# A graph network kernel: GpSimd prepares the next group of four scatters in the middle of the present one

### What does this kernel compute?

```python
edge_index = jnp.stack([src, dst])
x = _layernorm(x + gat(x, edge_index, edge_attr_4, ...))        # attention, softmax over edges of a node
x = _layernorm(x + gcn(x, edge_index, edge_weight, ...))        # two convolutions, 256 hidden
x = _layernorm(x + sage(x, edge_index, edge_weight, ...))
# the last layer swaps the two ends: it sums by src, not by dst
support = x @ weight
messages = support[dst] * edge_weight[:, None]
x = _layernorm(x + segment_sum(messages, src, 3125) + bias)
```

### Which lines change?

In both places the two small steps of a group (copies of the row numbers and of the records; in the front end the addition of the logits and the copy of the slots) are now issued between the second and the third scatter of the group before. Their waits move with them. The first group's steps stand ahead of everything.

```diff
     def program(pool):
-        def group(g, h, again):
+        def stage(g, h, again):
             at = g * SC_EACH + (first + h) * SC_EACH
             if again:
 
                 pool.wait_ge(landed[h], g * (SC_EACH * 8))
             pool.tensor_copy(row[:, h, :], col(slots, at, SC_EACH))
             pool.tensor_copy(rec[:, h, :, :], col(records, at, SC_EACH)).then_inc(staged, 1)
+
+        def send(g, h, following=None):
             pool.wait_ge(staged, g + (h + 1))
             pool.sem_inc(issued, 1)
             for n in range(SC_EACH):
+                if following is not None and n == SC_EACH // 2:
+                    stage(*following)
                 pool.indirect_dma_start(table, bass.IndirectOffsetOnAxis(row[:, h, n:n + 1], 0),
                                         rec[:, h, n, :], None).then_inc(landed[h], 16)
 
         assert groups % 2 == 0
-        for h in range(2):
-            group(0, h, False)
+        stage(0, 0, False)
+        send(0, 0, (0, 1, False))
         if groups > 2:
-            with pool.Fori(1, groups // 2) as i:
-                for h in range(2):
-                    group(i * 2, h, True)
+            send(0, 1, (2, 0, True))
+            if groups > 4:
+                with pool.Fori(1, groups // 2 - 1) as i:
+                    send(i * 2, 0, (i * 2, 1, True))
+                    send(i * 2, 1, (i * 2 + 2, 0, True))
+            send(groups - 2, 0, (groups - 2, 1, True))
+        send(groups - 2, 1)
         for h in range(2):
             pool.wait_ge(landed[h], groups // 2 * SC_EACH * 16)
```

```diff
-                    for g in range(GROUPS):
+                    def ready(g):
+
                         here = slice(g * G, (g + 1) * G)
                         pool.wait_ge(logit_summed, g + 1)
                         pool.tensor_tensor(records[:, here, R_EA:R_EA + HEADS], src_logit[:, g % 4, :, :],
                                            edge_logit[:, here, :], ALU.add).then_inc(logit_ready, 1)
                         pool.wait_ge(slotted, g + 1)
                         pool.tensor_copy(dst_slots[:, here], slot_d[:, g % 4, :]).then_inc(numbered, 1)
+
+                    ready(0)
+                    for g in range(GROUPS):
                         pool.wait_ge(logit_ready, g + 1)
                         pool.wait_ge(numbered, g + 1)
                         for j in range(g * G, (g + 1) * G):
+                            if j == g * G + G // 2 and g < GROUPS - 1:
+                                ready(g + 1)
                             sem = lanes.next(pool)
                             pool.indirect_dma_start(by_dst, bass.IndirectOffsetOnAxis(dst_slots[:, j:j + 1], 0),
                                                     records[:, j, :], None).then_inc(sem, 16)
```

### What does the profiler show before the change?

The page is one execution under the profiler, slowest core; times in us unless marked ns, Lnnn a source line. Parts: engine busy times, 40 slices in busy tenths (PEclk is TensorE's granted clock), DMA queues, the critical chain, the costliest instruction groups (busy, mean ns, idle before and its releaser), DMA issues. The chain is left out here.

```text
span 4620.5 us, 63817 instructions
## 1 busy us (share of the span) xinstructions
PE 3036.3 (66%) x11605; PEld 1663.8 (36%) x11606; DVE 2542.6 (55%) x4870; ACT 1759.4 (38%) x3973; POOL 2943.6 (64%) x3207
## 2 busy tenths in 40 slices
PE   6466665376777666555546555796777799677773
PEld 6344443144444343333323333342222244222221
DVE  9355554666666663344443444574566554555556
ACT  1111111266666553333323333344444433344444
POOL 8666666666666566666656666676666667566662
PEclk9677777589899885666655666798899999899986
DMA  3211110355555152222242222235666611456653
GB/s 100 73 45 61 47 58 18 113 168 164 164 166 161 53 148 88 87 88 87 87 133 86 87 88 87 73 77 157 172 174 177 173 56 40 141 173 177 173 168 123
DMA packets 207412, 520.84 MB, mean 113 GB/s; under 512 B 63334, under 2 KB 70638, under 8 KB 206892
## 3 DMA queue, kind: packets, MB, share of 16 engines
q0 software_dynamic: 157600, 413.73, 31.4%
q1 hardware_dynamic: 49714, 105.90, 7.1%
HBM read 475.94 MB, written 43.49 MB: 112 GB/s over the span
## 5 line engine op out<-in xcount | busy, mean ns | idle before, releaser
L1602 PE MATMUL g_part<-g_rows,g_hot 128*128 x3328 | 1569.6, 621 | 858.3 <-ACT g_rows L1523 518.0
L1578 DVE TENSOR_TENSOR k_acc<-k_acc,g_part 128x256 f32 (+1 forms) x1664 | 920.6, 553 | 1071.8 <-PE g_part L1602 361.1
L1602 PEld LDWEIGHTS g_part<-g_rows,g_hot 128*128 128x128 f32 x3328 | 761.9, 247 | 1665.8 <-issue 1594.4
L1523 ACT ACTIVATE g_rows<-g_rows,k_rec 128x256 f32<-128x256 f32 (+1 forms) x1176 | 664.6, 577 | 1108.5 <-PE g_part L1602 276.9
L1186 POOL DMA_INDIRECT at_rows<-h_table,at_index x392 | 393.6, 1004 | 245.4 <-ACTq L1212 129.2
L1543 POOL DMA_INDIRECT g_rows<-support,g_index x392 | 380.6, 971 | 222.5 <-issue 121.5
L1248 PE MATMUL at_part<-at_rows,at_hot 128*128 x832 | 398.9, 564 | 186.8 <-DVE at_hot_first L1262 69.5
L1543 POOL DMA_INDIRECT g_rows<-hidden_scaled,g_index x392 | 383.7, 979 | 216.4 <-issue 131.1
L1543 POOL DMA_INDIRECT g_rows<-x_scaled_w,g_index x392 | 383.5, 978 | 211.9 <-issue 126.3
L1543 POOL DMA_INDIRECT g_rows<-x,g_index x392 | 382.2, 975 | 212.4 <-issue 128.9
L639 POOL DMA_INDIRECT edges_by_dst<-fr_records,f_dst_slots x392 | 383.8, 979 | 167.5 <-issue 166.8
(11 more groups left out here) (409 smaller groups left out, 3715.5 us busy)
## 6 DMA issues: line engine op xcount, KB each, us to landing
f_rows<-low_rows SPq DMA_DIRECT2D x28, 896.0 KB
x<-n_out SPq DMA_DIRECT2D x50, 256.0 KB
f_x_in<-in_x SPq DMA_DIRECT2D x25, 256.0 KB
h_table<-f_h SPq DMA_DIRECT2D x25, 256.0 KB
gat_h_all<-h_table SPq DMA_DIRECT2D x5, 1280.0 KB
n_x<-in_x SPq DMA_DIRECT2D x25, 256.0 KB
n_x<-x SPq DMA_DIRECT2D x25, 256.0 KB
support<-k_acc SPq DMA_DIRECT2D x25, 256.0 KB
```

Of the source, the lines that this page charges most:

```text
L1523: act.activation(rows[:, n, :], rows[:, n, :], ACT.Copy, scale=col(rec[:, :, R_W], g * BT + (h * BT + n))).then_inc(weighed, 1)
L1578: dve.tensor_tensor(here, here, part[u % RING][:, 0:width].unsqueeze(1), ALU.add).then_inc(added, 1)
L1602: pe.matmul(part[u % RING][:, 0:width], hot[:, u % (2 * HOTS), :], rows[:, bass.ds(place[n], 1), :].rearrange("p o f -> p (o f)"), start=T ...
```

### What were the times without the change?

| | |
|---|---|
| time, median of 3 runs | 4623.43 us (4618.84 to 4632.12) |
| the profiled execution's own time | 4622.31 us |
| its span | 4620.5 us |
| TensorE busy | 3036.3 us (66%) |
| GpSimd busy | 2943.6 us (64%) |
| VectorE busy | 2542.6 us (55%) |
| ScalarE busy | 1759.4 us (38%) |
| scatters by destination (L639), 392 | 383.8 us busy, 167.5 us idle before them |
| scatters by source (L212), 392 | 425.0 us busy, 171.0 us idle before them |

### What did the forecast say?

The prediction counted GpSimd's saving only where GpSimd ends a stage, other engines setting the pace elsewhere. Gains of 10 + 5 + 1 + 3 = 19 us gave 4604 us, with a range of 4590 to 4619.

### What happened to the run time?

Change in run time: +6.0%.

The changed kernel takes 4906.84 us (median of 9 executions, 4863.43 to 4919.54), the kernel before 4628.3 us (10 executions). The ratio is 1.0598, 95% interval 1.0571 to 1.0626: 279 us slower. The profiled execution of the changed kernel is one of its quicker ones, with a span of 4872.7 us against 4620.5 us, 252 us more.

What follows compares the result with a forecast made beforehand.

Steps and rivals of the forecast that it cites:

- What GpSimd saves in a group: Scatters by source: the 0.49 us semaphore wait vanishes per group, the copies stay; 16.7 us over 34 groups, at most 14.7 over 30.
- GpSimd ends those two stages: Stages with 34 and 30 groups: GpSimd finishes last, so about 10 and 5 us of its saving show.
- in the front end the other engines set the pace: Scatters by destination: GpSimd waits 59.4 us for VectorE's slots, so some 45 us saved over 98 groups mostly don't count.
- 3 us of the tail: End of the front end, where GpSimd lags: the only saving there that counts, about 3 us.
- the earlier wait for landed scatters: Copies wait two scatters earlier for landing; if over 2.5 us, groups stall: 0.2 us in 80 groups gives 4640 us; slower 0.07.
- the 0.79 us ahead of each group: Scatters by source: idle time before a group's first scatter, against 0.30 us before the next; 0.49 us read as GpSimd's semaphore.

### Why was the prediction wrong?

The prediction was 4604 us, 19 us faster; the kernel became 279 us slower. The main cause: with the pause ahead of each group gone, GpSimd issued its scatters so densely (about 1.4 us free time in four scatters, 2.0 us before) that TensorE's semaphore increments reached the other engines up to 51 us late. ScalarE, VectorE and then TensorE itself stood still. With the free time put back as useless work, a memset of 0.71 us in each group with the steps (a group's copies) still in the middle, the kernel took 4524.43 us where the kernel before took 4530.72 us on the same chip. There the changed kernel was not run; its nearest relative, with the steps one scatter later and no pause, took 4845.57 us.

- What GpSimd saves in a group: the sum is right, in part by luck. The prediction said 0.49 us, 14.7 us over 30 groups and 16.7 us over 34. Measured from first to last scatter: 184.8 to 169.9 us (14.9) and 210.4 to 193.2 us (17.2). But in the even rhythm a group's free time fell from 2.0 to 1.4 us, by about 0.6 us, since the copies now stand in a gap that is there anyway; longer pauses here and there took part of it back.
- That GpSimd ends those two stages, 4.8 and 12 us behind the others, so that its saving shows as about 5 and 10 us: right for the kernel before, wrong for the one after. This is the step that failed. It took the work of TensorE, VectorE and ScalarE as fixed and asked only who ends last. They finished 111 and 120 us behind GpSimd, and the stages grew from 188.8 to 281.2 and from 216.2 to 314.6 us.
- That in the front end the other engines set the pace, so that nothing but 3 us of the tail can change: the same mistake. They do set it, but GpSimd's scatters slow them. The front end grew by 53 us, and GpSimd's wait for the slots, read as a sign of slack, from 59.4 to 171.5 us.
- The way that it named to a slower kernel, the earlier wait for landed scatters, was not the cause: these waits took 15.0 us of GpSimd's time in all, and of the two stages that grew by over 90 us they took 0.4 us in one and nothing in the other. With the steps one scatter later the loss stayed, 315 us over the kernel before.
- Of the 0.79 us ahead of each group, 0.49 us were read as the way of GpSimd's own semaphore and as pure loss. The first fits: in the late stages a wait for another such semaphore brought 0.79 us back, though only 0.28 us in the front end. The second is wrong: without this free time the stages beside the scatters lose up to 98 us.

What is shown: the free time between scatters decides, by whatever it is made (a wait, one memset, three memsets), and not the place of the steps. What is read from the traces alone: that increments are held back, and not matmuls. The number of long delays goes with the time of the front end: 102 increments over 5 us late at 869.6 us, 64 at 796.5 us with a memset of 400 columns, 4 at 763.3 us with one of 720. What stays open is the path on which scatters and increments meet. One candidate, not tried: each scatter itself ends in semaphore writes. The Trainium skill, in "DMA: Bandwidth & Descriptors", section "Why a DMA increments its semaphore by 16 and not by 1", says that all 16 DMA engines add one for a DMA that GpSimd issues; the waits in this kernel count 16 for each scatter, which agrees, but no run here shows that these writes are what TensorE's wait for. It is open as well whether the sum of free time counts or the number of gaps of about 0.5 us or more (one in four when slow, two to four when quick; with two, of 0.61 and 0.49 us, a third of the front end's loss stayed). And it is open why the front end of the kernel before, with 2.0 us free, took 816.4 us in the result and already had 73 increments over 5 us late.

### What carries over to other kernels?

A gap on an engine that issues many small DMAs in the background is not always waste. After closing it, compare the other engines' busy time with it and behind it, as in the table by stretches: 131 matmuls in 171 us beside it, 322 in 110 us behind it is the sign. When consumers of TensorE wait on "remote" while TensorE's rows show the work long done, try a filler of under a microsecond on the issuing engine before looking for a cause in the waiting ones.

### What did the runs show that was not expected?

- TensorE's increments were up to 51.2 us late beside dense scatters of GpSimd; those of VectorE and ScalarE at most 0.06 us in the same two stages.
- Three held increments came within 0.11 us in a pause of 2.20 us of GpSimd, but of the 19 late ones in the stage with 30 groups 15 came in the middle of its even rhythm. So a pause isn't needed for one to come through.
- The kernel before has some of this too: in its front end increments of TensorE were over 1 us late 312 times, 1210 us in sum. The sum doesn't follow the time: it was 1295 us in the changed kernel (230 times), 918 us with the memset of 720 columns (329 times) and 372 us with three memsets of 265 columns (152 times), and the last two front ends took 763.3 and 764.8 us. Only the delays over 5 us go with it.
- A wait for a semaphore of GpSimd's own, set by its last instruction, cost 0.79 us in the late stages and 0.28 us in the front end (the same memset ahead of both).
- GpSimd's own short register instructions, usually about 0.04 us, took over 0.5 us 15 and 14 times in the two slow stages of the changed kernel, and never in those stages of the kernel before, of the one with the memset of 720 columns and of the one with three memsets. So GpSimd too is held up there, and whether its pauses let the increments through or have the same cause isn't shown.
